# Expert results sent home by indirect scatters, and attention sums taken from a column of ones, in a four-layer transformer program

## The edit

Three things are changed. First, each row of the sorted table is now 130 numbers wide: behind the 128 values stand the token's own number in a table `back` and the place of its second copy; VectorE works out from them a row number for each row of a block (`block_to`), GpSimd scatters each block's result there with one indirect DMA when the block is done, and SyncE brings each item's results in with one plain DMA (`got`) after all blocks of the stream. The second sorted table, its zero fill, the plain stores and the gathers are gone; there is one sorted table of each stage. Second, the exponentials of the shifted cross attention have no accumulated sums; the division takes the sums from the values' column of ones. Third, the table of turns of every engine is new. Besides, the biases of the later blocks are found in 2 operations in place of 15, and some small constants and rooms are laid out anew.

```diff
 TURNS = {
-    "tensor": (...), "scalar": (...), "vector": (...), "gpsimd": (...), "sync": (...)
+    "tensor": (...), "scalar": (...), "vector": (...), "gpsimd": (...), "sync": (...)
 }
...
# ScalarE, L1_xattn
-                        i = act(Pq[:, t, :], Pq[:, t, :], ACT.Exp, bias=s.negm[:, t, now:now + 1], scale=-1.0,
-                                accum_out=s.sums[:, t, now:now + 1])
+                        i = act(Pq[:, t, :], Pq[:, t, :], ACT.Exp, bias=s.negm[:, t, now:now + 1], scale=-1.0)
...
# VectorE, L1_xattn
-            def sums_kept(sums):
-                v.wait_ge(s.exps, v.next(s.exps, H))
-                return v.e.tensor_copy(s.sums[:, :, :], sums)
-            yield from finish(s, b, j, sums_kept, s.T_V)
+            v.next(s.exps, H)
+            yield from finish(s, b, j, lambda sums: v.e.tensor_copy(s.sums[:, :, :], sums), s.T_V)
...
# VectorE, further_blocks
-                for e in range(E):
-                    own = mine_of[:, :, e:e + 1].to_broadcast([128, MORE, FT])
...
-                    i = tt(part, own, b_e, ALU.mult)
-                    step(i)
-                    if e:
-                        i = tt(s.block_b[:, :, :], s.block_b[:, :, :], part, ALU.add)
...
+                step(tt(each, mine_of.unsqueeze(2).to_broadcast([128, MORE, FT, E]), b_e, ALU.mult))
+                red(s.block_b[:, :, :], each, ALU.add).then_inc(s.placed, 1)
...
# VectorE, sorted_experts, for each block
+                if n == E:
+                    v.wait_ge(s.placed, (ITEMS + 2) * (w + 1))
+                at = SORT["first_rows"][:, n:n + 1] if n < E else s.block_at[:, n - E:n - E + 1]
+                stt(s.block_to[:, n % 6:n % 6 + 1], s.block_rows[:, n % 8, D + 1:], at, s.block_rows[:, n % 8, D:D + 1], ALU.is_equal, ALU.add)
...
# VectorE, sorted_experts, at the end
-                v.wait_ge(s.moved[k % 2], MOVED * w + MOVED // 2 + 64 * (k // 2 + 1))
+                v.wait_ge(s.lanes[k], lane_base(w + 1, k))
...
# GpSimd, sorted_experts
-                if m == 0:
-                    for k in range(2):
-                        g.wait_ge(s.stored[k], 16 * stores_before(w + 1, k))
-                if m >= 2:
-                    g.wait_ge(s.moved[m % 2], MOVED * w + MOVED // 2 + 64 * (m // 2))
-                for k in range(2):
-                    for t in range(TOK):
-                        g.e.indirect_dma_start(s.got[:, m, k, t, :], None, s.sorted_y[:, :], place(s, m, k, t)).then_inc(s.moved[m % 2], 16)
+                for n in range(BLOCKS if j % ITEMS == 0 else 0):
+                    yield
+                    g.wait_ge(s.y_out, BLOCKS * w + n + 1)
+                    to = bass.IndirectOffsetOnAxis(s.block_to[:, n % 6:n % 6 + 1], 0)
+                    g.e.indirect_dma_start(s.back[:, :], to, s.block_y[:, n % 2, :], None).then_inc(s.stored[n % 2], 16)
+                yield
...
# SyncE, sorted_experts
-            for n in range(BLOCKS):
+            for n in itertools.chain(range(4), range(8, MORE + 4)):
                 yield
                 d.wait_ge(s.y_out, BLOCKS * w + n + 1)
-                to = s.sorted_y[n * ROOM:n * ROOM + 128, :] if n < E else s.sorted_y[bass.DynSlice(row_of[n - E], 128), :]
-                dma(to, s.block_y[:, n % 2, :], s.stored[n % 2])
...
+            for m in range(ITEMS):
+                yield
+                for k in range(2):
+                    d.wait_ge(s.stored[k], 16 * stores_before(w + 1, k))
+                rows_of = s.back[BACK + 2 * S * m:BACK + 2 * S * (m + 1), :].rearrange("(t p k) d -> p t k d", t=TOK, k=2)
+                dma(s.got[:, m, :, :, :], rows_of, s.lanes[m])
```

More of the change, by code:

```diff
@@ L43 @@
 SORTED_ROWS = E * ROOM + 128 * (MORE + 1)
+SORTED_W = D + 2
+BACK = 128
 ROW = 12
 TURNS = {
[L49 to L79, removed]
@@ new lines @@
+    "scalar": ("22114100110023002200430031001100230022006300110023003300430011002300332003120011001200103001331061004230710045"
+        "01040260013900320039004300201063004020b310031063003501020030010b0030020600130030012010030083002010330043004020"
+        "06003400500100101901320106003001030133003300a4003200860064003b003600430023006400220022004400220022004400220022"
+        "00380024003100210011006200240024002200230023002100220033002300210022003200410044004200110011001200220031001300"
+        "21001100130021001100110011002100140012001100210022001100110041002400120032002400340045002300210025003200210011"
+        "00120012005100130022002100220042001200220022004200430031002100310011002100310023001200110021002400311002236310"
+        "231020010200300102002500c2004600420042003200580042005210220022100210440050100110060142027200220072004001030020"
+        "01a40083008400420032004010030022200200240026002210020030100a0046003700240122002001220152008500c400430142014200"
+        "42001200430022102010041004002800280022100600341007004001020130014200220072004300400244008300220024004200430022"
+        "007400240026002400280026003b0042004200120012001300240025003200320013001100140031003100430013001500410031004300"
+        "14001100130041003100a41001100110011001100a310011001340026001a0013001h2003200bg100b10061006200b004001n200400132"
+        "00300163010301bl10091003100b1020012012c00140010200b20093003900bf100610031003100b104002300192004001320080013300"
+        "510012003a00ck100f3020106001a0014200700131003200210012023a00ck100f20501030010010u20130010400c201080102100k1003"
+        "0020103c103010u001f0020210060106010i002510040060100c00l001c010320100100c010i1009100302001030012001500111001100"
+        "11001100110011001100110021001200110045200410054030013001l010c02130010011301030016001d10023006200360034100b0033"
+        "100611060100110010300130016300430076004410670024001010031035010400300103003001b0012001b3003300560014003b010600"
+        "4300130203009c001b0034006c001400310060300300101006003010502002100210062004120600100120011001040010010500200120"
+        "0110012001100120012c00220011001200110048"),
@@ new lines @@
+    "vector": ("22110011003300334400511043340400501001204301020012024100404003010200120331200202005500106011001001003200331266"
+        "11300146003100260030101020231030103211631003123001010045023600201100200300140050010010030062110010030013005003"
+        "03101300301033010101020033012401001030203300120053010100120020023300330046003700403003004010040100224010042340"
+        "10042320100423020303002300140033002200220012002200220023002200220021003200220052011002120020100120220011002100"
+        "13002100110011001200110011002200110011002300110013002100110011004100110012002201200203002010030020200200120031"
+        "00220012001200120012001200210024002100110011002200110011003201100212001100210011001100203002002100120031002100"
+        "32002100210042002100210011002200220012002200210022007210071200110031002441008300330055005100420026005200120043"
+        "00411020105200121043004100221042100701300171100421040044003001220134008300970020015002b01001100300510013102100"
+        "1300110032001100201004100100480038007010042007010101040043001400210022004400400143007701400110014002a010041003"
+        "00250031001210050021002400340014002010041048003001020105007110020100100520430044014001530047014001400284004100"
+        "44002400540014003400140044002400480037003010010010101400242016003300130111010100210021001002010021001100301001"
+        "00101011001020130015002100130110010200110021002002310011003010013011001200270031001301100102001100210020023100"
+        "11003010012001002100130013001200210023011102010021002100320011002220041001100110012002203200600130113010700120"
+        "02c0040a0103010n00501030209020731030102200c00103020l010c01300220103020c020030072001001030010020100c31103110b01"
+        "02010d0050103020303043006010320020010300130011001200c3120301030101010h0260103020401063003010331001002200110012"
+        "00c31003100301030201010g04601030203010c30030102200c41003030101021001100p026010302130013010e010c010031003010012"
+        "06010f0032010c003010302030013020301100103001k0600320030100200302040203010010020103003310030022100c110021002200"
+        "26006003010011001002040022001100110010300110012002200220011001200240022001110021001100110011001100110011001100"
+        "11001100110011001100110011002200220011001100110011001200150011102020a2100510022004100140020100100b030031001030"
+        "12b035001100303001b012002003210b0200130031001100113300b0110b2630022030030120010b012002403083402221200210201030"
+        "20100120012012001020010020300110102010200200200100220230023001200120020100230010010200100112020010031001010010"
+        "0201022201100121010103020020020100200201002200100110012003100110011001100220022002200220012m004300210012002200"
+        "1200240012001500110036"),
@@ new lines @@
+    "gpsimd": ("39110011001170110011002200110011001100110011d0200d010011001100130011001100220021001100110022002010020120100201"
+        "20100201109001093300110011001100110011001100410022001100210012002220013002610011001100110011001100110011001100"
```

(113 more changed lines are left out.)

99 lines of the change are left out of this document (37 added, 62 removed).

## The program it belongs to

```python
# L1 cross attention: 16 heads of 8, a relative term that is shifted to the left
ac = jnp.einsum('bhtd,bhsd->bhts', qh + b_u[None, :, None, :], kh)
bd = left_shift(jnp.einsum('bhtd,hmd->bhtm', qh + b_v[None, :, None, :], ph))
scores = jnp.where(mask[:, None, :, :], (ac + bd) / math.sqrt(D_K), -jnp.inf)
attn = jax.nn.softmax(scores, axis=-1)
out = jnp.einsum('bhts,bhsd->bthd', attn, vh).reshape(b, t, H_SIZE) @ w_o

# feed-forward of L2 (gelu) and L3 (relu): 8 experts, the best 2 for each token
top_vals, top_idx = jax.lax.top_k(logits, 2)
for e in range(8):
    y = act(flat_x @ W1[e] + b1[e]) @ W2[e] + b2[e]
    output = output + weight_of[e] * y          # zero unless e is one of the token's two
```

## Where the time went without the edit

| what | value |
|---|---|
| median of 3 executions | 2279.9 us (2273.23 to 2286.44) |
| profiled execution, its own time | 2300.3 us |
| its span in the profile | 2298.5 us |
| mean granted TensorE clock | 0.89 |
| PE, DVE, ACT, POOL busy | 79%, 62%, 46%, 16% of the span |
| chain that ended last, by engine | PE 43%, DVE 24%, DMA 15%, POOL 5%, ACT 4%, issue 4%, SPq 4% |

### Profiler output for the unedited kernel

The page is one execution under the profiler, slowest core; times in us unless marked ns, Lnnn a source line. Parts: engine busy times, 40 slices in busy tenths (PEclk is TensorE's granted clock), DMA queues, the critical chain, the costliest instruction groups (busy, mean ns, idle before and its releaser), DMA issues.

```text
span 2298.5 us, 40299 instructions
## 1 busy us (share of the span) xinstructions
PE 1805.3 (79%) x14664; PEld 1401.9 (61%) x14664; DVE 1420.6 (62%) x4850; ACT 1051.3 (46%) x2820; POOL 358.8 (16%) x324
## 2 busy tenths in 40 slices
PE   6587899999994876769998888989859557765682
PEld 5455686767762644547896677666549435644682
DVE  5578525787774866767767656766652356568422
ACT  2266525676663765664122445544325236521340
POOL 3300100000002000000103000001530464123114
PEclk9899999999996987879999899999769769975796
DMA  4224190000006786683002323331027424232263
GB/s 163 72 73 117 63 361 1 1 1 1 1 1 177 202 241 184 175 240 115 1 1 52 90 63 98 77 82 40 20 71 216 130 76 103 76 110 78 96 211 93
DMA packets 213421, 228.48 MB, mean 99 GB/s; under 512 B 16212, under 2 KB 187116, under 8 KB 212584
## 3 DMA queue, kind: packets, MB, share of 16 engines
q1 hardware_dynamic: 209128, 217.51, 32.5%
q0 software_dynamic: 4096, 8.40, 1.3%
HBM read 130.86 MB, written 94.58 MB: 98 GB/s over the span
## 4 chain that ended last, share of the span: by engine, by line
PE 43%; DVE 24%; DMA 15%; POOL 5%; ACT 4%; issue 4%; SPq 4%; another core or an unknown queue 1%; DVEq 0%; POOLq 0%; ACTq 0%
PE banks L677 38%; DMA stacks<-region 6%; SPq L2549 4%; DMA skew<-region 3%; DVE P L1742 3%; DVE region L1806 2%; ACT P L1421 2%; PE banks L992 2%; DVE region L1742 2%; POOL route L2518 1%; DVE P L1996 1%; POOL sorted_x L2431 1%; DVE negm L1753 1%; DMA P<-skew 1%
## 5 line engine op out<-in xcount | busy, mean ns | idle before, releaser
L1421 ACT ACTIVATE P<-P,negm 128x256 f32<-128x256 f32 x512 | 253.8, 498 | 112.0 <-DVE negm L1976 55.7
L2391 POOL TENSOR_TENSOR rstd<-rstd,pows 128x2 f32<-128x2 f32 x96 | 68.3, 712 | 1364.3 <-DVE rstd L1746 1363.9
L1421 ACT ACTIVATE P<-banks 128x512 f32<-128x512 f32 (+2 forms) x392 | 187.0, 510 | 181.1 <-PE banks L677 174.3
L677 PE MATMUL banks<-xnT,region 128*128 128x256 f32 x672 | 182.7, 388 | 6.4 <-ACT xnT L1421 5.0
L1753 DVE TENSOR_REDUCE negm<-banks 128x2 f32<-128x512 f32 (+1 forms) x264 | 149.9, 590 | 44.6 <-PE banks L677 41.7
L677 PE MATMUL banks<-kz,qs 128*128 128x256 bf16 (+1 forms) x512 | 131.0, 289 | 48.8 <-DMA kz<-stacks 25.3
L677 PE MATMUL banks<-bands,identb 128*128 128x160 bf16 (+1 forms) x768 | 148.6, 255 | 0.0
L677 PE MATMUL banks<-region 128*32 128x256 f32 (+6 forms) x922 | 127.0, 360 | 20.8 <-ACT region L1421 9.6
L677 PE MATMUL banks<-qv,region 128*128 128x256 bf16 (+2 forms) x512 | 116.4, 270 | 29.4 <-ACT P L1421 14.4
L677 PEld LDWEIGHTS banks<-xnT,region 128*128 128x128 f32 x672 | 122.7, 193 | 26.2 <-ACT xnT L1421 9.9
L677 PE MATMUL banks<-qs,kz 128*128 128x256 bf16 (+2 forms) x512 | 117.8, 271 | 24.9 <-ACT P L1421 18.4
(11 more groups left out here) (289 smaller groups left out, 4505.8 us busy)
## 6 DMA issues: line engine op xcount, KB each, us to landing
stacks<-region SPq DMA_DIRECT2D x178, 192.0 KB, 3.0
skew<-region SPq DMA_DIRECT2D x64, 256.0 KB
sorted_x<-qs SPq DMA_DIRECT2D x2, 5120.0 KB
sorted_y<-qs SPq DMA_DIRECT2D x2, 5120.0 KB
qs<-stacks SPq DMA_DIRECT2D x24, 408.0 KB
kz<-stacks SPq DMA_DIRECT2D x48, 192.0 KB
skew<-region SPq DMA_DIRECT2D x64, 128.0 KB
skew_room<-skew SPq DMA_DIRECT2D x32, 256.0 KB, 3.8
```

What stands on the lines that cost most here:

```text
L677: return p.e.matmul(o, lhsT, rhs, start=start, stop=stop)
L1421: return a.e.activation(o, i, f, **kw)
L2391: g.e.tensor_tensor(room[:, :, 0], room[:, :, 0], pows[:, :], ALU.pow).then_inc(done, 1)
```

## Measured

The kernel now needs 3.3% less time.

| what | before | after |
|---|---|---|
| median | 2281.1 us (4 executions) | 2203.56 us (4 executions) |
| ratio to before, 95% interval | 1 | 0.9665 (0.9628 to 0.9701) |
| profiled execution, its span | 2298.5 us | 2199.5 us |
| mean granted TensorE clock | 0.890 | 0.923 |
| PE, DVE, ACT, POOL busy | 79%, 62%, 46%, 16% | 81%, 65%, 47%, 18% |

The kernel is 77.5 us faster, 3.4%; 2253 us and a range from 2230 us had been predicted. The two profiled executions lie 99 us apart, because the one of before was some 19 us slower than its kernel's median.

What follows compares the result with a forecast made beforehand. The prediction took the chain of waits, notably each result's move home, to bound the time where the change acts. Its terms summed as 2279.9 - 15 - 7 - 5 = 2253 us, with the order at zero; range 2230 to 2279.

Steps and rivals of the forecast that it cites:

- the end of the program: After the last block's result: one scatter and four plain loads, 8.5 us, replace 23.4 us of store and gathers; 15 us less.
- the end of the first expert stage: The same store leaves the chain at 1837.81, beside the running next stage; 7 us, including something for a 14.5 us stall.
- the shifted cross attention: Half of 512 accumulator reads go, 48 us of ScalarE, which is busy 201 of 310 us there; 5 us back.
- The new order is the part that no row prices: The new table of turns on every engine: counted as zero, with a wide range.
- The way to be slower that was feared: Long stages: new order stalls a stream, scatters hold result buffers 3.6 us, not 1.5; about 2299 us, chance of slower 0.09.

## Looking back

### Why the prediction was wrong

The prediction gave three gains and no term for the order: 15 us at the end of the program, 7 us at the end of the first expert stage, 5 us in the shifted cross attention, 2253 us in sum. The kernel takes 2203.56 us, 77.5 us less than before (ratio 0.9665, 0.9628 to 0.9701), and lies outside the range of 2230 to 2279.

The step that failed is "The new order is the part that no row prices; I count it as zero". The main cause of the measured gain is the new order in the two expert stages: it lets the blocks of stream 0 run while stream 1 is still being routed. With the changed kernel altered only in that those blocks stood behind the routing, on each engine, the kernel took 2254.44 us where the changed kernel beside it took 2198.69 us, 56 us. (This alteration makes stream 0 wait somewhat longer than the old order did, 67 us from its last rows to its first result in the last stage for 48 before and 17 after.) With the whole old order under the new code it took 2263.31 us beside 2285.4 us of the kernel before.

That there was something to gain could have been read ahead, though not how much. In the profile of before, TensorE is busy for 83 of 130 us at a granted clock of 0.66 around the start of the last expert stage (2040 to 2170 us); stream 0's last rows had left for the sorted table at 2105.4 us and its first block was multiplied at 2141.7, when stream 1's last item was being routed; in the first expert stage 27 us passed in the same way (1680.3 to 1707.3). A table of turns can't be priced line by line, but an interval in which a stream is ready and its work isn't issued can be looked for. The range reached 23 us below the forecast and 26 above it, but the only effect of the order that the prediction weighed was a stall. The Trainium skill (Perfetto Trace Analysis, Optimization Strategy) says that where the most contended engine changes over time, interleaving the regimes may help; this case agrees, with 879 matrix products in that window after the change for 517 before.

Point by point:

- The end of the program, 15 us: right in the number, by two errors that nearly cancel. From the last block's result to the end it was 24.9 us and is 10.6, so 14.3 us less, with either order (10.6 us with the old one too). The last scatter was put at 3.6 us, its issue and its landing, and took 2.56 (the 2.35 us that stood for the landing had begun with the issue of the last gather); the four loads were left about 4.9 us of the 8.5 and took 3.00. So VectorE could start 5.9 us after the last result. On the other hand the 23.4 us of store and gathers were not empty, as the prediction had it: VectorE added three of the four items between the gathers, and only 1.26 us of additions came after them, where now all 4.8 us do.
- The end of the first expert stage, 7 us: right way, smaller. With the old order kept, stream 1's L2 expert stage took 187.0 us for 190.0 before, 3 us less, which is little more than the 2 us by which two executions of one kernel differ in this stage (161.9 and 163.7 us).
- The shifted cross attention, 5 us: not resolved. With the accumulated sums put back the stage took 361.0 us instead of 356.5 (354.8 in a repeat); under the old order it was 362.3 us with them and 364.3 without. Two executions with the sums and the same code and order in this stage took 363.1 and 353.5 us. The whole kernel's time doesn't resolve it (ratios 0.9692 and 0.9665, intervals overlap). That ScalarE had slack was the right reading: of the 48 us taken from it at most a few show.
- The three terms together, 27 us, against 22 us measured for the code without the order (0.9892, 0.9854 to 0.9931): the sum of what was priced held, but its parts less well. Only the end of the program shows its term in the traces; another 10.5 us lie between the end of the L3 cross attention and the last block's result (148.8 and 138.3 us), for which there was no term, in a pair of profiled executions that lie 34 us apart where the medians lie 22.
- The sum as a form was wrong too. The order alone, with the gathers kept, gave 32 us (2253.31 beside 2285.4) and the code alone 22, but both together 77.5. The gathers eat up part of what the order wins: VectorE works in order, and where it waited for stream 0's gathers, stream 1's next result waited 15 us behind it. With stream 0's additions moved behind the last result that wait fell to 1.8 us, and the stretch up to the last result from 124.3 to 104.1 us, but the tail grew by 11.6 us for the gathers of both streams. The median fell by 10.7 us (6 us by the ratios, whose intervals overlap). So the mechanism is shown in the traces; that it is the whole surplus of some 20 us is not. In the first expert stage, with the new order and the gathers, a like wait of 16 us stands in the trace (two results of stream 1 at 1766.4 and 1782.8 us), and was not tried by itself. In the two kernels that have the code of one and the order of the other, the steps of GpSimd and SyncE had to be placed anew, where the results were ready, and another placement might give a few us more or less.
- The way to be slower that was feared, results held longer by a scatter than by a store, did not come: with the old order and the scatters the last expert stage's blocks took 108.3 us from the first to the last result where the stores took 117.7 (2142.9 to 2251.2, and 2153.6 to 2271.3). The 3.6 us for which a scatter was to hold its buffer had the same double counting; the last one took 2.56 us.

What isn't explained is the fine part of the order outside the expert stages. The three kernels with the new order in the table, the one with late blocks too, are 29 to 37 us ahead at the end of the L2 cross attention, beside which the routing for the L2 experts runs, and each of them gives 16 us back in the L3 self attention (166 to 167 us for stream 1, where it took 150.7). On the new code the two nearly cancel: 27 us ahead of the old order at the end of the L2 cross attention (1654.1 and 1681.3), 20 of them given back between the two expert stages. No run took this apart.

### What to carry to other kernels

Where two streams share in-order engines, look first for a stretch in which one stream has its inputs and no engine works on it: here the 36 us between the last rows of stream 0 and its first block product in the last expert stage, and 27 us in the first. A change of order that fills it can be worth more than all operations that a change removes (here 56 us, where the new code under the old order gave 22). And put nothing that waits for a slow transfer of one stream ahead of the other's work on an in-order engine; if the transfer can be made while the work runs, one block at a time, the good order becomes usable.

### What the runs showed of the hardware

In these traces GpSimd issues an indirect DMA of 128 rows (64 KB) in 0.94 to 1.2 us (mostly 0.96), with 0.3 us between two that follow each other, whether it scatters or gathers, so the 16 gathers at the end took 20 us; the same data by four plain DMAs of SyncE has landed 3.0 us after the last scatter. The last scatter took 2.56 us from the start of its instruction to its landing, 0.96 us of them on GpSimd, and the last gather 2.35 us. The Trainium skill (DMA: Bandwidth & Descriptors, Anatomy of one DMA — SWDGE (gpsimd) path) has 2.0 us plus the bytes over 436,000 for such a DMA, which would be 2.15 us for these 64 KB, an estimate; the trace agrees within about 0.4 us.

The read of the accumulator is an instruction of its own, 187 ns behind each exponential of 494 ns. Taking 256 of them away freed 48 us of ScalarE and shortened the stage by no more than the 10 us by which its length differs between executions. The transfers into and out of the skewed table take 29% of the chain of waits of that stage before (760 to 1045 us, 19.6% and 9.6%), with a DMA share of 0.75 before and 0.77 after.
